# Reordering VectorE, GpSimd and ScalarE steps in the feed-forward blocks of an adaLN transformer layer

### Which function is being tuned?

```python
h = layernorm(x) * (1 + ca) + sa
x = x + ga * linear_attention(h)            # 16 heads, causal prefix sums
h = layernorm(x) * (1 + cb) + sb
xq = fp4_quant_dequant(h)                   # blocks of 16: scale = max|.|/6, rounded to an FP4 grid
g, u = xq @ fp4(w_gate).T, xq @ fp4(w_up).T # 256 -> 704
hid = silu(g) * u
x = x + gb * (fp4_quant_dequant(hid) @ fp4(w_down).T)
```

### Which lines change?

The second norm's statistics of the last pair of tiles move on VectorE from the end of block 2 into the seam before it; the power that makes the reciprocal deviation moves on GpSimd from block 3 to block 2, and the shift on VectorE from block 3 to the end of block 2. On GpSimd, gain and shift of x's pair 3 go ahead of block 3's scaling and division. VectorE's blocks 3 and 4 are written out with a new order, and in blocks 5 and 6 the addition of the down product goes ahead of the maxima. On ScalarE, the normalisation of pair 3 goes ahead of the high copy of x's pair 2, and in block 4 the activation and the copies of the hidden rest go ahead of the absolute values of the hidden tile and of x.

```diff
 # GpSimd, feed_forward
+                if T == 2:
+                    second_rstd(TILES - 1)
                 if s in X_ROUND_IN and not early:
                     x_scale(X_ROUND_IN[s])
                 if T == 1:
                     x_gain(2)
                     h_scale(0, lambda: x_shift(2))
+                elif T == 3:
+                    x_gain(3)
+                    x_shift(3)
+                    h_scale(2)
                 elif 0 <= T - 1 < OWN:
                     h_scale(T - 1)
-                if T == 3:
-                    second_rstd(TILES - 1)
                 if 0 <= T < OWN:
                     h_divide(T)
-                if s in X_SHIFT_IN and T != 1:
+                if early and s in X_SHIFT_IN:
...
 # ScalarE, feed_forward
                     h_high(T - 3)
-                    if T > 3:
+                    if T > 4:
                         h_abs(T - 1)
-                    if s in X_ABS_IN:
-                        x_abs(X_ABS_IN[s])
                     gate_activated(T)
                     if T - 3 in REST_ON_TENSOR:
                         h_rest(T - 3)
+                    if T == 3:
+                        x_norm(3)
                     if s in X_TRANSPOSE_IN:
                         x_high(X_TRANSPOSE_IN[s])
-                    if T == 3:
-                        h_abs(2)
-                        x_norm(3)
+                    if T in (3, 4):
+                        h_abs(T - 1)
+                    if T == 4:
+                        x_abs(3)
...
 # VectorE, seam
                 row_statistics(TILES - 2)
+                row_statistics(TILES - 1)
...
 # VectorE, feed_forward
                     h_scales(2, 0)
-                    row_statistics(TILES - 1)
+                    second_norm_shift(TILES - 1)
                     return
-                scale, rounded = (table.get(s) for table in (X_SCALE_IN, X_ROUND_IN))
-                low = T - 3 >= 0 and T - 3 not in REST_ON_TENSOR
-                if scale is not None:
-                    x_maxima(scale)
+                if T == 3:
+                    h_product(3, 0)
+                    x_low(2)
+                    added(0)
+                    h_round(2, 0)
+                    h_scales(3, 0)
+                    return
+                if T == 4:
+                    x_maxima(3)
+                    x_scales(3)
+                    x_reciprocals(3)
+                    h_product(4, 0)
+                    h_round(3, 0)
+                    added(1)
+                    h_scales(4, 0)
+                    return
...
                 for n in range(len(pieces(T - 1))):
                     h_round(T - 1, n)
-                if T == 3:
-                    second_norm_shift(TILES - 1)
                 for n in range(len(pieces(T))):
                     h_product(T, n)
                 if s in X_TRANSPOSE_IN:
                     x_low(X_TRANSPOSE_IN[s])
+                if T < OWN - 1:
+                    added(T - 3)
                 for n in range(len(pieces(T))):
-                    h_scales(T, n, T - 3 if T < OWN - 1 else None)
+                    h_scales(T, n)
                 if T == OWN - 1:
                     added(T - 3)
```

More of the change, by code:

```diff
@@ L1538, in h_product, with h_scales @@
                                         ALU.mult).then_inc(F["h"], 1)
-            def h_scales(T, n, add=None):
+            def h_scales(T, n):
                 t, (lo, hi) = T % 4, pieces(T)[n]
@@ L1545, in h_scales @@
                                         apply_absolute_value=True).then_inc(F["hmax"], 1)
-                if add is not None:
-                    added(add)
                 dve.wait_ge(F["hmax"], m)
@@ L1612, in feed_forward @@
                     h_scales(2, 0)
-                    row_statistics(TILES - 1)
+                    second_norm_shift(TILES - 1)
                     return
-                scale, rounded = (table.get(s) for table in (X_SCALE_IN, X_ROUND_IN))
-                low = T - 3 >= 0 and T - 3 not in REST_ON_TENSOR
-                if scale is not None:
-                    x_maxima(scale)
+                if T == 3:
[14 more added lines that the diff above has]
+                    return
+                rounded = X_ROUND_IN.get(s)
+                low = T - 3 not in REST_ON_TENSOR
                 if rounded is not None:
@@ L1622, in feed_forward @@
                     h_low(T - 3, 0)
-                if scale is not None:
-                    x_scales(scale)
                 if rounded is not None:
@@ L1628, in feed_forward @@
                     h_low(T - 3, 1)
-                if scale is not None:
-                    x_reciprocals(scale)
                 for n in range(len(pieces(T - 1))):
                     h_round(T - 1, n)
-                if T == 3:
-                    second_norm_shift(TILES - 1)
                 for n in range(len(pieces(T))):
```

### What does the profiler show before the change?

One profiled execution on the slowest core, in us unless ns is written; L12 is line 12 of the kernel. 1 busy time (PEld: TensorE's weight loads), 2 busy tenths in 40 slices (PEclk: granted clock), 3 DMA queues, 4 the chain that ended last, 5 costly groups with the idle time before them and its releaser, 6 DMA issues.

```text
span 198.7 us, 3516 instructions; the slowest of 8 cores (195.9 to 198.7 us)
## 1 busy us (share of the span) xinstructions
PE 173.7 (87%) x1236; PEld 135.3 (68%) x1236; DVE 139.8 (70%) x320; ACT 103.7 (52%) x205; POOL 110.1 (55%) x140
## 2 busy tenths in 40 slices
PE   3999889999989979999989899899923969799994
PEld 3975365644776755688868688679913768698984
DVE  1358898873778963558849986977946468676983
ACT  3106979879858675546366718325413146233430
POOL 5197464598178853060775694783753746245540
PEclk9978999999999999999999999999995799999999
DMA  4999940000000000000000000000000000010002
GB/s 101 262 284 344 303 149 3 2 0 2 0 3 0 3 0 0 0 3 2 0 5 3 0 3 0 0 0 3 0 0 28 0 0 26 0 30 28 0 31 78
DMA packets 6677, 8.43 MB, mean 42 GB/s; under 512 B 514, under 2 KB 5506, under 8 KB 6660
## 3 DMA queue, kind: packets, MB, share of 16 engines
q1 hardware_dynamic: 6512, 8.19, 13.5%
q10 hardware_dynamic: 148, 0.01, 0.1%
HBM read 7.16 MB, written 1.05 MB: 41 GB/s over the span
## 4 chain that ended last, share of the span: by engine, by line
PE 36%; DVE 23%; issue 14%; ACT 13%; POOL 10%; DMA 2%; ACTq 0%; POOLq 0%; DVEq 0%
PE banks L1162 10%; PE banks L1214 6%; PE banks L979 3%; PE banks L1074 3%; POOL f_hv L506 2%; ACT ex L672 2%; DVE f_hmax L1544 2%; DMA brow<-kv_bias 2%; PE banks L1082 2%; ACT ex L677 2%; DVE f_h L1537 2%; PE banks L1006 2%; POOL rstd L395 2%; DVE f_hsc L1549 1%; DVE f_hs L1526 1%
## 5 line engine op out<-in xcount | busy, mean ns | idle before, releaser
L506 POOL TENSOR_TENSOR f_hv<-f_h,f_hr 128x704 f32<-128x704 f32 (+2 forms) x10 | 12.1, 1212 | 15.3 <-DVE f_hr L1552 15.3
L1162 PE MATMUL banks<-guH,f_xqTH 128*128 128x512 f32 (+1 forms) x48 | 19.7, 410 | 0.5 <-ACT f_xqTL L740 0.5
L1162 PE MATMUL banks<-guH,f_xqTL 128*128 128x512 f32 (+1 forms) x48 | 18.5, 385 | 0.0
L451 POOL TENSOR_SCALAR_AFFINE_SELECT sT<-sT 128x1024 f32<-128x1024 f32 x8 | 8.8, 1095 | 17.5 <-ACT sT L775 17.3
L1162 PE MATMUL banks<-guL,f_xqTH 128*128 128x512 f32 (+1 forms) x48 | 18.4, 383 | 0.0
L496 POOL TENSOR_TENSOR f_ha<-f_ha,f_hnsc 128x704 f32<-128x704 f32 (+2 forms) x10 | 11.5, 1149 | 10.0 <-DVE f_ha L1530 9.7
L948 PE MATMUL banks<-wqkv,hT 128*128 128x512 f32 x32 | 15.6, 609 | 0.9 <-ACT banks L654 0.9
L979 PE MATMUL banks<-hT,wqkv 128*128 128x512 f32 x32 | 15.1, 605 | 1.2 <-DVE phiT L1386 1.1
L1214 PE MATMUL banks<-wdH,hqTH 128*128 128x256 f32 x48 | 12.6, 292 | 2.0 <-issue 2.0
L1386 DVE SCALAR_TENSOR_TENSOR phiT<-banks,bqk,ex 128x512 f32<-128x512 f32 x8 | 6.0, 751 | 11.3 <-ACT ex L677 11.3
L893 PE MATMUL banks<-causal,ident 128*128 128x128 f32 x52 | 9.8, 365 | 3.5 <-POOL causal L376 3.5
(11 more groups left out here) (182 smaller groups left out, 512.7 us busy)
## 6 DMA issues: line engine op xcount, KB each, us to landing
phiT<-x_first SPq DMA_DIRECT2D x2, 512.0 KB, 9.8
X<-x_own SPq DMA_DIRECT2D x2, 512.0 KB, 10.5
wmod_sb<-wmod SPq DMA_DIRECT2D x1, 1024.0 KB, 11.8
out<-X SPq DMA_DIRECT2D x8, 128.0 KB, 1.7
raw_d<-w_down SPq DMA_DIRECT2D x1, 704.0 KB, 10.6
raw_gu<-w_gate SPq DMA_DIRECT2D x1, 640.0 KB, 10.2
raw_gu<-w_up SPq DMA_DIRECT2D x1, 640.0 KB, 9.0
wmod_sb<-wmod SPq DMA_DIRECT2D x1, 512.0 KB, 8.6
```

Of the source, the lines that this page charges most:

```text
L451: nc.gpsimd.affine_select(out=b, in_=b, compare_op=ALU.is_ge, fill=0.0, base=0, pattern=[[0, HPC], [1, P]], channel_multiplier=-1).then_in ...
L506: nc.gpsimd.tensor_tensor(blocks(hv[:, T % 2, lo:hi]), blocks(h[:, T % 2, lo:hi]), per_block(hr[:, T % 4, lo // BLK:hi // BLK], (hi - lo) ...
L1162: last = nc.tensor.matmul(banks[:, base + piece, 0:w], x[:, T // 2 % 2, kc, p, :], g[:, kc, lo:lo + w], start=(n == 0), stop=(n == len(pro ...
```

### How fast was the old version?

| | before |
|---|---|
| median of 3 runs | 200.36 us (199.95 to 202.02) |
| profiled execution | 200.4 us; span of its slowest core 198.7 us |
| cores | 195.9 to 198.7 us |
| TensorE busy | 173.7 us (87%) |
| VectorE busy | 139.8 us (70%) |
| ScalarE busy | 103.7 us (52%) |
| GpSimd busy | 110.1 us (55%) |

### Faster or slower?

Faster: a run takes 4.6% less time than it did.

The kernel after the change takes 191.4 us (median of four runs, 191.23 to 191.59) against 200.3 us before (four runs, 199.95 to 202.02): a ratio of 0.954 (95% interval 0.948 to 0.960), 8.9 us less. Of all the runs told of here one, of 209.5 us with ScalarE's block 4 undone, fell into a slower state, in which the cores of one die showed a granted clock of 0.82 to 0.84, and it is left out of that kernel's median. The span of the slowest core falls from 198.7 to 189.5 us, 9.2 us; core 6 is the slowest in both.

The account below looks back on a forecast made before the run. TensorE's wait for VectorE's addition of row tile 0 was taken as the bound; serial gains of 5.4 to 6.3, 1.3 and 2.02 us, less 0.5, plus 0.8, less 0.8, net about 9, gave 191.3 us, range 189.3 to 194.3.

Parts of the forecast that it names:

- The statistics: On VectorE, ahead of the last norm's shift: they may hold VectorE up by 0.7 us.
- serial terms: Feed-forward blocks: TensorE's earlier restart, full clock and no wait before tile 1's down product add up to 8.7 to 9.6 us.
- the first term: TensorE's idle time of 7.18 us before VectorE's addition of row tile 0: TensorE resumes 5.4 to 6.3 us earlier.
- The clock term: Six products on TensorE after the idle time: started over 2.71 us, about 1.3 us more than at full clock; should vanish.
- the wait of 2.02 us: Before tile 1's down product: caused by ScalarE standing 4.29 us for x's absolute values; the new order takes it away.
- way to slower: Additions ahead of maxima delay division 0.8 us over four blocks, x's third pair sets TensorE's restart: about 203.5 us; chance 0.02.
- the addition of tile 1: On VectorE, now following a rounding: put at 0.5 us of TensorE waiting.
- block 5: VectorE's addition ahead of the maximum there releases TensorE 0.8 us sooner.
- block 6: VectorE's maximum there waits behind an addition that waits for the down product: about 0.8 us back.
- the net gain: Whole kernel, gains less costs: about 9 us, for a time of 191.3 us.

### Why was the prediction right, and where it was not?

The main cause: two chains that both began late met at the down product of tile 1, and the change shortens both. One ran from the last norm's shift through VectorE's product, subtraction and maximum to the addition that frees TensorE's bank. The other ran from the same shift through GpSimd's gain and shift of x's third pair, VectorE's maxima, GpSimd's division and ScalarE's absolute values to ScalarE's activation and its copies of the hidden rest, which stood behind these values. It hung on the first chain too: GpSimd's gain stood behind its division of block 3, which waits for VectorE's reciprocal behind the addition. In the kernel before (start, duration, engine, line, operation, tiles, idle time before and its releaser):

```profile
152.71 1.39 POOL L506 TENSOR_TENSOR f_hv<-f_h,f_hr 128x704 f32<-128x704 f32 x1 [3.36 <-DVE f_hr L1552]
154.06 1.27 POOL L464 TENSOR_TENSOR f_h<-f_xn,cb_row 128x512 f32<-128x512 f32 x1
156.72 0.69 DVE L1489 TENSOR_REDUCE f_xmax<-f_h 128x32 f32<-128x512 f32 x1 [4.09 <-POOL f_h L470]
160.36 0.38 ACT L745 ACTIVATE hqTL<-banks 128x256 fp32r<-128x256 f32 x1
```

The first chain let TensorE restart at 152.22 us after 7.18 us of idle time; the second let the down product begin at 160.84 us, when the first of the copies had ended (160.74 us). After the change TensorE restarts at 145.54 us after 0.81 us, and the down product begins at 150.23 us without a wait.

Taking out only one of three parts shows that each of them is needed: with VectorE's old order of block 3 put back the kernel took 196.6 us, with GpSimd's old order of block 3 197.2 us, with ScalarE's old order of block 4 195.3 us, against 191.4 us. The early norm alone, on the kernel before, brought it from 200.6 to 198.1 us, and VectorE's new order alone made it 201.6 us. The three losses of 5.2, 5.8 and 3.9 us add up to far more than the 8.9 us gained, since each late chain alone holds TensorE up (for 4.77, 4.07 and 3.52 us) and lets its clock fall (to 0.50, 0.50 and 0.52 behind the wait).

Point by point:

- *That TensorE's wait of 7.18 us ends with VectorE's addition, which stood behind the norm's power, and that TensorE would restart 5.4 to 6.3 us sooner:* right in the mechanism, and a little too cautious. It restarts 6.36 us sooner, measured from the transposes of x's pair 1, and the addition ends at 145.39 us, ahead of the 145.9 to 146.8 us put down for it. Most of this is VectorE's order: alone it brings the restart 5.8 us sooner, the early norm alone 2.4 us. ScalarE's copy, which now stands behind its normalisation, does hold the subtraction up, by 0.86 us. The statistics, feared to hold VectorE up by 0.7 us, did not: they ended at 135.97 us, when the absolute values that VectorE then needs were ready.
- *That the restart, the clock and the wait for the copies are serial terms (5.4 to 6.3, 1.3 and 2.02 us, together 8.7 to 9.6):* this step failed. The low clock and the wait fill one interval, the 8.62 us from restart to down product, whose end x's third pair set. With constants multiplied in the gap, TensorE's gate and up products ran at a granted clock of 1.00, and the down product still began 8.63 us after the restart. In the same way the first term is worth nothing without the others: with VectorE's order alone TensorE restarted 5.8 us sooner, stood 2.59 and 5.91 us later on, and the time rose. The sum held all the same, because with both chains short the whole interval falls to TensorE's own work of 4.69 us: 3.93 us less, which is the low clock's 1.90 us (6.59 us of products in place of 4.69) and the wait's 2.02 us together. The clock term was 1.3 us and too small: it counted six products (1.23 us longer by the traces), and the slow stretch also held the transposes ahead of them and the first products behind them.
- *That the wait of 2.02 us was ScalarE's order:* half right. With only ScalarE's old order put back the down product waits 3.52 us. But with only GpSimd's old order put back VectorE stands 4.12 us and TensorE 4.07 us, so x's third pair had to come early as well; the prediction named that pair only in its way to slower, and GpSimd's order nowhere.
- *That the addition of tile 1, now behind a rounding, would cost 0.5 us:* near. TensorE stands 0.58 us, and the stretch is 0.74 us longer.
- *That block 5 gives 0.8 us:* too large. TensorE's wait does fall from 1.48 to 0.68 us, but the down product of tile 2 now waits 0.33 us for the copies and begins 4.76 us after the first gate product of tile 5 in place of 4.27; 0.23 us are left. The copies stand behind the hidden tile's absolute values, as before, and these come later: as the maximum of block 4 now follows the addition, GpSimd's division starts 1.21 us after that gate product (155.67 less 154.46) and not with it (164.33).
- *That block 6 takes 0.8 us back, the maximum waiting behind an addition that waits for the down product:* right; from that addition to the end it is 0.89 us longer, and the chain that ended last shows the maximum there:

```profile
169.70 0.42 DVE X L1525
170.12 0.80 DVE f_hmax L1549
```

The predicted time of 191.3 us thus agrees with the measured 191.4 us for a sum whose size was right and whose parts were not independent. That it agrees to 0.1 us is luck. By the prediction's own terms the net gain was 8.2 to 9.1 us, and "about 9" is the upper end of that; and its errors cancel, as the restart gave 0.5 us and the clock 0.6 us more than put down (the restart by the middle of its range), block 5 0.6 us less, and the waits for the additions cost some 0.3 us more.

### What carries over to other kernels?

When several engines run in order towards the same product, look for every chain that ends just behind the first one: shortening one alone moves the idle time (here, with VectorE's new order alone, from 7.18 and 2.02 us to 1.35, 2.59 and 5.91 us) and brings little or even loses. A part's worth in such a change is seen by undoing it alone in the finished kernel, and by doing it alone in the old one; the two answers differ (5.2 us lost when VectorE's new order of block 3 was undone, and 1.0 us lost, not gained, when VectorE's whole new order was made alone). A low clock or a wait inside an interval is a gain only if nothing else sets that interval's end.

### What did the runs show of the hardware?

A small tensor-scalar operation of VectorE whose tiles lie in SBUF (and not in the PSUM banks) lasts in these traces at least until the GpSimd operation ends that runs when it starts. In the changed kernel the scales of 128x44 and 128x32 take 0.18 us when GpSimd is idle, but in blocks 3 and 4:

```profile
147.94 0.78 DVE L1552 TENSOR_SCALAR f_hsc<-f_hmax 128x44 f32<-128x44 f32 x1
...
149.76 0.93 DVE L1499 TENSOR_SCALAR f_xsc<-f_xmax 128x32 f32<-128x32 f32 x1
...
163.84 0.18 DVE L1552 TENSOR_SCALAR f_hsc<-f_hmax 128x44 f32<-128x44 f32 x1
```

```profile
147.29 1.39 POOL L496 TENSOR_TENSOR f_ha<-f_ha,f_hnsc 128x704 f32<-128x704 f32 x1
149.26 1.40 POOL L506 TENSOR_TENSOR f_hv<-f_h,f_hr 128x704 f32<-128x704 f32 x1 [0.58 <-DVE f_hr L1555]
```

The first two VectorE rows end at 148.72 and 150.69 us, GpSimd's at 148.68 and 150.66 us. These two, each fitted in between the reciprocals and maxima ahead of tile 1's addition, make VectorE's work there 1.35 us longer (0.60 and 0.75 above 0.18): in the kernel before the same two took 0.18 us each, with GpSimd idle, and packing the blocks closer set them beside GpSimd's work. TensorE then waits 0.58 us for that addition, which by an estimate bounds what the delay cost there. The Trainium skill says so of the waiting on its page "SBUF — State Buffer", section "Who interferes with whom": VectorE in a two-port mode, which tensor-scalar can enter, and GpSimd exclude each other, and the one that comes second waits for the whole of the other's operation. The trace agrees on the waiting, to within 0.04 us; that these two ran in such a mode no run here shows. An operation that reads PSUM was not held: at 127.48 us one of 128x16 (`den<-banks`) took 0.16 us while GpSimd worked from 127.33 to 128.60 us.

The price of the clock's fall hung on its place. The kernel before, in three windows (bounds and length; busy time and number of instructions of TensorE, of its weight loads, of VectorE, ScalarE and GpSimd; granted clock; share and GB/s of DMA):

```profile
149.50:152.20 2.70, 0.00 (x0) 0.01 (x1) 2.67 (x6) 1.57 (x3) 0.00 (x0) 0.50 0.01 3
153.10:155.70 2.60, 2.60 (x8) 2.10 (x8) 0.00 (x0) 1.15 (x2) 2.52 (x3) 0.50 0.11 36
156.40:158.80 2.40, 2.40 (x13) 1.89 (x11) 1.98 (x5) 0.00 (x0) 0.99 (x2) 1.00 0.00 0
```

The clock is at its lower level (0.50, 1.2 GHz) in the gap, stays there when TensorE works again, and is back at 1.00 (2.4 GHz) in the third of them. The Trainium skill has this on its page "TensorE: Matmul & The Clock Gate", section "What's actually happening": the lower level is the default, and activity releases the clock. The trace agrees. What I had not expected is that the same fall cost nothing in the kernel before, where another chain set the end, but was on the path in the changed kernel with VectorE's old order of block 3 (6.58 us from restart to down product in place of 4.69, without a wait). It cost 2.80 us (6.29 in place of 3.49) in the kernel before with constants multiplied in TensorE's gap, where it came at the down product of tile 1 after a wait of 3.78 us.
